# TensorE's loop written out, and g made first in its block, in an attention and feed-forward kernel

## The chip, the cores and the metric

The kernel runs on one core of a Trainium2 chip. The metric is the device time of one execution in microseconds (us). TensorE, VectorE, ScalarE, GpSimd and SyncE each run a program of their own and meet at semaphores.

## The reference

One layer: attention with low-rank projections, a residual and a layer norm, then a gated feed-forward with integer weights, a residual and a layer norm. There are 32 batches of 512 rows, 256 columns, 8 heads of 32, and a hidden width of 768.

```python
def _lowrank(xh, U, V, b):
    t = jnp.einsum('bshd,hrd->bshr', xh, V)
    return jnp.einsum('bshr,hdr->bshd', t, U) + b
q, k, v = (_lowrank(xh, U, V, b) for U, V, b in ...)
scores = jnp.einsum('bqhd,bkhd->bhqk', q, k) / DH ** 0.5
out = jnp.einsum('bhqk,bkhd->bqhd', jax.nn.softmax(scores, axis=-1), v)
x = _layernorm(x + out.reshape(b_, s_, D))
gate, up = jnp.einsum('bsd,hd->bsh', x, wg), jnp.einsum('bsd,hd->bsh', x, wu)
x = _layernorm(x + jnp.einsum('bsh,dh->bsd', jax.nn.silu(gate) * up, wd))
```

## The kernel before

The order of all work is written out by hand. Time is cut into steps, one for each batch (32) and five more to drain, and each step into 8 blocks, numbered 0 to 7. Every stage of a batch has a lag in blocks (LAG_G = 1, LAG_EXP = 8, LAG_FFN = 25 and so on), so that in one block the engines work on several batches at once. A batch is done in two halves of four heads; the first half meets a stage four blocks before the second. The function `blocks` of each engine lists what that engine does in a block, in order; the engines run through it at their own pace and wait for each other's semaphores.

For the change these stages matter. In blocks 1 and 5 TensorE makes g, the product of the transposed batch with the combined query and key weights (`make_g`, lines 572 to 582, three matmuls into the bank `ps_m`). ScalarE rounds it into `gt_hi` (`high_g`, line 797), VectorE takes the rest into `gt_lo` (`low_g`, line 997), and SyncE spreads both by DMA over `g_stack`, which the scores of two blocks later read. Later in the same block TensorE makes a small product into the same bank (`make_c`, lines 584 to 590), ScalarE copies it (`copy_c`, line 804), and TensorE then sums the probabilities in that bank (`prob_sums`, line 649). `misc_free` makes every user of `ps_m` wait until the user before it has been read: `make_c` waits for `gt_lo`, `prob_sums` for `copy_c`.

The feed-forward part (`half_ffn`) has a gate half after the first scores of a block and an up half at its end. ScalarE takes the tanh of the gate (`tanhs`, line 858), VectorE multiplies (`gate`, line 1052, and one block later `hidden`, line 1062), ScalarE rounds the product (`high_hidden`, line 865), and GpSimd takes the rest (`split_hidden`, line 449), which the down projection (line 712) reads. In block 1 of a step VectorE has `output` instead of `hidden`. All engines also do in each block: four matmuls of key scores (line 623) and four of scores (line 602) on TensorE, four exponentials on ScalarE (`exps`, line 824), four maxima on VectorE (`maxima`, line 1005), and sums of probability tiles on GpSimd (lines 415 and 419). GpSimd adds the residual (line 431) in block 4, and the scale of a layer norm (from line 435) in blocks 1 and 5, after VectorE's statistics (lines 1034 and 1040).

Each engine writes out its first steps and its last, and loops over those between. The loop of SyncE, GpSimd, ScalarE and VectorE holds 3 steps, TensorE's holds 12 and makes two trips, from step 8 to step 31.

Of the kernel before, what the change touches and what calls it, by code (L numbers as in the profile page):

```python
# [23 lines left out]
RING = 3  # L24
# [45 lines left out]
def build(nc, x, Uq, Vq, bq, Uk, Vk, bk, Uv, Vv, bv, w_gate, w_up, w_down, out):  # L70
    NB, SEQ, DIM = x.shape
# [12 lines left out]
    assert NG == 2 and KD == 2 and HT == 6 and NB >= 8  # L84
    PEEL = 4 + (NB - 4) % RING
    TRIPS = (NB - PEEL) // RING
    PE_PEEL = 4 + (NB - 4) % (4 * RING)
    PE_TRIPS = (NB - PE_PEEL) // (4 * RING)

    x_tiles = x.rearrange("b (p t) d -> b p t d", t=T)  # L90
    out_tiles = out.rearrange("b (p t) d -> b p t d", t=T)
# [8 lines left out]
    with ExitStack() as ctx:  # L100
# [385 lines left out]
        def _(pe):  # L486
# [85 lines left out]
            def make_g(s, i):  # L572
                b, g = at(s, i, LAG_G), i // 4
                if not b:
                    return
                if isinstance(b.n, int) and b.n == 0 and g == 0:
                    pe.wait_ge(prep_w, 1)
                wait(pe, g_in[1 - g], 64 * b.n + (64 if g else 0))
                misc_free(s, i, "g")
                mm(ps_m[:, 0, :], wg_hi[:, g, :], xt[:, 0, :], start=True, stop=False)  # L580
                mm(ps_m[:, 0, :], wg_lo[:, g, :], xt[:, 0, :], start=False, stop=False)
                mm(ps_m[:, 0, :], wg_hi[:, g, :], xt[:, 1, :], start=False, stop=True).then_inc(g_ready, 1)
# [31 lines left out]
            def key_scores(s, i, j):  # L614
                b = at(s, i, LAG_EXP)
                if not b:
                    return
                g, k = i // 4, i % 4
                if k == 0 and j == 0:
                    pe.wait_ge(neg_in[g], 32 * b.n + 32)  # L620
                wait(pe, exp_done, b.u(g) * (GH * T) + k * GH + j - 1)
                slot = slot_of(b, g, j)
                mm(ps_st[:, j % 2, :], k_stack[0:ROWS, slot, k * P:(k + 1) * P], g_stack[0:ROWS, slot, :],  # L623
                   start=True, stop=True).then_inc(st_ready, 1)
# [94 lines left out]
            def blocks(s, general):  # L719
                for i in range(BLOCKS):  # L720
                    key_scores(s, i, 0)
                    scores(s, i, 0)
                    if i % 4 == 3:
                        transpose_max(s, i)
                    half_ffn(s, i, 0, general)
                    if i % 4 == 1:
                        make_g(s, i)
                    key_scores(s, i, 1)
                    scores(s, i, 1)
                    if i % 4 == 0:  # L730
                        transpose_x(s, i)
                    if i % 4 == 2:
                        transpose_sums(s, i)
                    key_scores(s, i, 2)
                    scores(s, i, 2)
                    if i % 4 == 1:
                        make_c(s, i)
                    values(s, i)
                    if i % 4 == 1:
                        prob_sums(s, i)  # L740
                    if i == 7:
                        transpose_x1(s, i, 0)
                    if i == 0:
                        transpose_x1(s, i, 1)
                    key_scores(s, i, 3)
                    scores(s, i, 3)
                    half_ffn(s, i, 1, general)
                    if i % 4 == 3:
                        project(s, i)
                    number = s.c * BLOCKS + i  # L750
                    if s.trip is None and 1 <= number <= PREP_BANKS:
                        transpose_weights(number - 1)
                    if s.trip is None and number == PREP_BANKS + 4:
                        sum_low_weights()
# [5 lines left out]
            any_lo = pe.value_load(flag[0:1, 0:1].bitcast(I32))  # L760

            def rest(general):
                for s in range(2, PE_PEEL):
                    blocks(Step(s), general)
                with pe.Fori(0, PE_TRIPS) as trip:
                    rings = trip * 4
                    for c in range(4 * RING):
                        blocks(Step(PE_PEEL + c, rings), general)
                for s in range(NB, NB + 5):
                    blocks(Step(s), general)  # L770

            with pe.If(any_lo != 0):
                rest(True)
# [5 lines left out]
        def _(act):  # L779
# [73 lines left out]
            def tanhs(s, i):  # L853
                b, t = at(s, i, LAG_FFN), (i - LAG_FFN) % BLOCKS
                if b and t < HT:
                    act.wait_ge(gate_ready, b.n * HT + t + 1)
                    wait(act, hid_done, b.n * HT + t - 1)
                    nc.scalar.activation(tanh_g[:, t % 2, :], ps_f[:, 0, :], ACT.Tanh,  # L858
                                         scale=0.5 * QSCALE).then_inc(tanh_done, 1)
# [7 lines left out]
            def blocks(s):  # L867
                for i in range(BLOCKS):
                    exps(s, i, 0)
                    if i % 4 == 3:  # L870
                        high_neg(s, i)
                    tanhs(s, i)
                    if i % 4 == 1:
                        high_g(s, i)
                    exps(s, i, 1)
                    if i == 6 and (b := at(s, i, LAG_NORM)):
                        apply_norm(b, 0, range(2), x1_done)
                    if i == 2 and (b := at(s, i, LAG_NORM2)):
                        apply_norm(b, 1, range(2), y_done)
                    if i % 4 == 0:  # L880
                        high_x(s, i)
                    high_hidden(s, i)
                    exps(s, i, 2)
                    if i % 4 == 1:
                        copy_c(s, i)
                        copy_sums(s, i)
                    if i == 7:
                        high_x1(s, i, 0)
                    if i == 0:
                        high_x1(s, i, 1)  # L890
                    if i % 4 == 0:
                        copy_attention(s, i)
                    exps(s, i, 3)
                    if i == 6 and (b := at(s, i, LAG_NORM)):
                        apply_norm(b, 0, range(2, T), x1_done)
                    if i == 2 and (b := at(s, i, LAG_NORM2)):
                        apply_norm(b, 1, range(2, T), y_done)
                    number = s.c * BLOCKS + i
                    if s.trip is None and 1 <= number <= PREP_BANKS:
                        high_weights(number - 1)  # L900
# [12 lines left out]
        def _(dve):  # L913
# [157 lines left out]
            def blocks(s):  # L1071
                for i in range(BLOCKS):
                    maxima(s, i, 0)
                    if i % 4 == 3:
                        low_neg(s, i)
                    if i % 4 == 0:
                        scale_rows(s, i - 1)
                    hidden(s, i)
                    output(s, i)
                    if i % 4 == 1:  # L1080
                        low_g(s, i)
                    maxima(s, i, 1)
                    gate(s, i)
                    if i % 4 == 0:
                        low_x(s, i)
                    if i % 4 == 2:
                        invert_sums(s, i)
                    maxima(s, i, 2)
                    if i == 5 and (b := at(s, i, LAG_STAT)):
                        moments(b, 0, range(2, T), x1_summed, b.n + 1)  # L1090
                    if i == 1 and (b := at(s, i, LAG_STAT2)):
                        moments(b, 1, range(2, T), y_read, b.n * 2 + 2)
                    if i == 7:
                        low_x1(s, i, 0)
                    if i == 0:
                        low_x1(s, i, 1)
                    maxima(s, i, 3)
                    if i == 4 and (b := at(s, i, LAG_STAT - 1)):
                        moments(b, 0, range(2), x1_summed, b.n + 1)
                    if i == 0 and (b := at(s, i, LAG_STAT2 - 1)):  # L1100
                        moments(b, 1, range(2), y_read, b.n * 2 + 1)
                    number = s.c * BLOCKS + i
                    if s.trip is None and 1 <= number <= PREP_BANKS:
                        low_weights(number - 1)
                    if s.trip is None and number == PREP_BANKS + 2:
                        largest_low_weights()
                    if s.trip is None and number == PREP_BANKS + 5:
                        dve.wait_ge(flag_mm, 1)
                        v.tensor_copy(flag[:], ps_f[0:1, 0, 0:1]).then_inc(flag_done, 1)
# [30 lines left out]
```

## Time and profile before

| | |
|---|---|
| time, median of 3 runs | 1800.73 us (1800.39 to 1803.66) |
| the profiled execution | 1799.3 us, its span 1797.5 us |
| TensorE busy | 1680.3 us, 93% of the span |
| GpSimd busy | 1397.4 us, 78% |
| VectorE busy | 1258.9 us, 70% |
| ScalarE busy | 1122.2 us, 62% |
| mean granted TensorE clock | 0.983 |

The span runs from the first to the last instruction. Busy times overlap, since the engines work side by side, and matmuls are pipelined: the next one starts before the end that is shown for the one before. Starts of matmuls are therefore read rather than ends.

### The profile page before, as it was taken

To read this page: it belongs to the slowest core of one execution; us is meant where nothing else is said; L and a number is where in the kernel's file an instruction comes from. 1 tells how busy PE (TensorE), PEld (TensorE's weight loads), DVE (VectorE), ACT (ScalarE), POOL (GpSimd) and SP (SyncE) were. 2 spreads that over 40 slices of the span, in tenths; PEclk is the share of its full clock that TensorE was granted. 3 is DMA by queue.
4 is the path that set the end of the run, shared out by engine and by line. 5 is a ranking of instruction groups with operands and counts; after the bars stand their busy time and mean duration, and the time that the engine had idled before them with its cause. 6 is when DMAs were issued, how large, how long until landed. Compare 5 with 4: busy or idle time off the path is not lost.

```text
span 1797.5 us, 32753 instructions
## 1 busy us (share of the span) xinstructions
PE 1680.3 (93%) x9512; PEld 1089.5 (61%) x9512; DVE 1258.9 (70%) x2422; ACT 1122.2 (62%) x2122; POOL 1397.4 (78%) x903
## 2 busy tenths in 40 slices
PE   5777999999999999999999989999999999999986
PEld 4334666666666666666666656666666666666655
DVE  4655777777777777777777757777777777777643
ACT  0345667666666766666676656666666666666643
POOL 0247988888888888888988868988888888888882
PEclk9889999999999999999999999999999999999998
DMA  4554455445545544554455444455445545544200
GB/s 107 95 103 99 87 111 113 86 94 114 108 99 105 119 86 96 111 107 101 98 119 93 97 93 106 97 114 108 90 95 111 111 98 106 119 86 95 65 24 24
DMA packets 117123, 174.93 MB, mean 97 GB/s; under 512 B 18240, under 2 KB 54720, under 8 KB 116928
## 3 DMA queue, kind: packets, MB, share of 16 engines
q1 hardware_dynamic: 116928, 172.62, 46.7%
q8 instruction: 86, 1.41, 0.4%
q14 instruction: 109, 0.89, 0.2%
HBM read 53.02 MB, written 16.78 MB: 39 GB/s over the span
## 4 chain that ended last, share of the span: by engine, by line
PE 84%; DVE 5%; ACT 4%; issue 3%; POOL 3%; DMA 1%; SPq 0%; ACTq 0%; POOLq 0%; DVEq 0%
PE ps_f L698 18%; PE ps_pv L638 14%; PE ps_st L623 13%; PE ps_s L602 12%; PE ps_f L712 10%; PE ps_m L649 3%; PE ps_m L669 3%; DVE gt_lo L997 3%; ACT gt_hi L797 2%; PE ps_m L680 2%; PE ps_m L569 2%; PE ps_m L659 1%; PE ps_m L589 1%; ACT tanh_g L858 1%; POOL hid_lo L449 1%
## 5 line engine op out<-in xcount | busy, mean ns | idle before, releaser
L1005 DVE TENSOR_REDUCE row_neg<-ps_s 128x1 f32<-128x512 f32 x1024 | 694.4, 683 | 305.2 <-PE ps_s L602 297.9
L824 ACT ACTIVATE probs<-ps_st 128x512 f32<-128x512 f32 x1024 | 601.6, 600 | 305.4 <-PE ps_st L623 304.6
L419 POOL TENSOR_TENSOR tile_sum<-tile_sum,probs 128x1024 f32<-128x1024 f32 x256 | 608.2, 2392 | 4.0 <-ACT probs L824 4.0
L623 PE MATMUL ps_st<-g_stack,k_stack 100*128 100x512 f32 x1024 | 452.1, 442 | 4.7 <-issue 4.4
L602 PE MATMUL ps_s<-k_stack,g_stack 98*128 98x512 f32 x1024 | 415.5, 406 | 29.6 <-issue 14.1
L698 PE MATMUL ps_f<-x_t,gu_hi 128*128 128x512 f32 x1536 | 424.9, 399 | 5.7 <-DVE tanh_g L1052 3.1
L415 POOL TENSOR_TENSOR tile_sum<-probs 128x1024 f32<-128x1024 f32 x128 | 304.1, 2397 | 104.8 <-ACT probs L824 72.7
L698 PEld LDWEIGHTS ps_f<-x_t,gu_hi 128*128 128x128 f32 x1536 | 288.3, 190 | 82.5 <-DVE tanh_g L1052 6.3
L623 PEld LDWEIGHTS ps_st<-g_stack,k_stack 100*128 100x128 f32 x1024 | 195.3, 191 | 194.9 <-issue 138.0
L638 PE MATMUL ps_pv<-probs,x_v 128*32 128x512 f32 x2048 | 276.4, 612 | 0.0
L449 POOL TENSOR_TENSOR hid_lo<-hid,hid_hi 128x512 fp32r<-128x512 f32 x192 | 247.0, 1287 | 16.9 <-ACT hid_hi L865 15.1
L602 PEld LDWEIGHTS ps_s<-k_stack,g_stack 98*128 98x128 f32 x1024 | 198.3, 194 | 60.5 <-issue 24.2
L435 POOL TENSOR_TENSOR var_eps<-mean_var,eps 128x4 f32<-128x4 f32 x64 | 13.0, 203 | 262.6 <-DVE mean_var L1040 262.6
L712 PE MATMUL ps_f<-wd_hi,hid_hi 128*128 128x256 f32 x768 | 192.3, 289 | 5.5 <-POOL hid_lo L449 2.7
L712 PE MATMUL ps_f<-wd_hi,hid_lo 128*128 128x256 f32 x768 | 185.9, 281 | 0.0
L858 ACT ACTIVATE tanh_g<-ps_f 128x512 f32<-128x512 f32 x192 | 114.8, 598 | 97.9 <-PE ps_f L698 97.8
L712 PEld LDWEIGHTS ps_f<-wd_hi,hid_hi 128*128 128x128 f32 x768 | 146.7, 191 | 22.2 <-POOL hid_lo L449 11.6
L712 PEld LDWEIGHTS ps_f<-wd_hi,hid_lo 128*128 128x128 f32 x768 | 146.7, 191 | 2.6
L843 ACT ACTIVATE x<-x,shift,rstd 128x256 f32<-128x256 f32 x256 | 139.7, 602 | 12.2 <-POOL shift L444 12.2
L1052 DVE SCALAR_TENSOR_TENSOR tanh_g<-tanh_g,ps_f 128x512 f32<-128x512 f32 x192 | 130.2, 678 | 14.7 <-ACT tanh_g L858 14.7
L1062 DVE TENSOR_TENSOR hid<-tanh_g,ps_f 128x512 f32<-128x512 f32 x192 | 129.3, 673 | 6.4 <-PE ps_f L698 5.8
L865 ACT CAST hid_hi<-hid 128x512 fp32r<-128x512 f32 x192 | 118.0, 615 | 3.8 <-DVE hid L1062 3.8
(113 smaller groups left out, 1623.6 us busy)
## 6 DMA issues: line engine op xcount, KB each, us to landing
k_stack<-xt SPq DMA_DIRECT2D x256, 128.0 KB, 2.5
g_stack<-gt_hi SPq DMA_DIRECT2D x128, 256.0 KB
x_a<-in_L_attn_x SPq DMA_DIRECT2D x32, 512.0 KB, 7.7
k_stack<-xt SPq DMA_DIRECT2D x256, 64.0 KB, 2.1
g_stack<-gt_lo SPq DMA_DIRECT2D x64, 256.0 KB
x_v<-in_L_attn_x SPq DMA_DIRECT2D x64, 256.0 KB, 6.1
x_r<-in_L_attn_x SPq DMA_DIRECT2D x32, 512.0 KB, 6.7
out_x<-x SPq DMA_DIRECT2D x32, 512.0 KB, 2.7
```

Source lines behind the costliest of these rows:

```text
L415: nc.gpsimd.tensor_tensor(total, probs[:, (here - 1) % RING, heads, :], probs[:, here % RING, heads, :], ALU.add).then_inc(add_done, 1)
L419: nc.gpsimd.tensor_tensor(total, total, probs[:, here % RING, heads, :], ALU.add).then_inc(add_done, 1)
L449: nc.gpsimd.tensor_tensor(hid_lo[:, t, :], hid[:, t, :], hid_hi[:, t, :].bitcast(F32), ALU.subtract).then_inc(hlo_done, 1)
L602: mm(ps_s[:, q % 2, :], g_stack[0:NROW, slot, q * P:(q + 1) * P], k_stack[0:NROW, slot, :], start=True, stop=True).then_inc(s_ready, 1)
L623: mm(ps_st[:, j % 2, :], k_stack[0:ROWS, slot, k * P:(k + 1) * P], g_stack[0:ROWS, slot, :], start=True, stop=True).then_inc(st_ready, 1)
L638: last = mm(ps_pv[BLK * j:BLK * (j + 1), 0, :], x_v[:, k, h * DH:(h + 1) * DH], probs[:, here % RING, j, :], start=(k == 0), stop=(k == T ...
L698: last = mm(ps_f[:, w, :], weights[:, w, k, t * P:(t + 1) * P], x1_t[:, part, k, :], start=(n == 0 and k == 0), stop=(n == len(terms) - 1 ...
L712: last = mm(ps_f[:, pair, half * DIM:(half + 1) * DIM], part[:, k, t * P:(t + 1) * P], weights[:, k, :], start=(n == 0 and k == 0 and half ...
L824: nc.scalar.activation(probs[:, here % RING, j, :], ps_st[:, j % 2, :], ACT.Exp).then_inc(exp_done, 1)
L843: last = nc.scalar.activation(rows[:, t, :], rows[:, t, :], ACT.Identity, bias=shift[norm][:, t:t + 1], scale=rstd[norm][:, t:t + 1])
L858: nc.scalar.activation(tanh_g[:, t % 2, :], ps_f[:, 0, :], ACT.Tanh, scale=0.5 * QSCALE).then_inc(tanh_done, 1)
L1005: v.tensor_reduce(row_neg[:, g, j, q:q + 1], ps_s[:, q % 2, :], AX.X, ALU.max, negate=True).then_inc(max_done, 1)
```

## The change

TensorE's part after the first two steps becomes one run of written-out steps; the loops of the other engines stay. In blocks 1 and 5, `make_g` moves ahead of the gate half of the feed-forward on TensorE, `high_g` ahead of the tanh on ScalarE, and `low_g` ahead of `hidden` and `output` on VectorE. SyncE and GpSimd are left as they are.

```diff
-    PE_PEEL = 4 + (NB - 4) % (4 * RING)
-    PE_TRIPS = (NB - PE_PEEL) // (4 * RING)
...
@@ TensorE, blocks
                     if i % 4 == 3:
                         transpose_max(s, i)
-                    half_ffn(s, i, 0, general)
                     if i % 4 == 1:
                         make_g(s, i)
+                    half_ffn(s, i, 0, general)
                     key_scores(s, i, 1)
...
@@ TensorE
             def rest(general):
-                for s in range(2, PE_PEEL):
-                    blocks(Step(s), general)
-                with pe.Fori(0, PE_TRIPS) as trip:
-                    rings = trip * 4
-                    for c in range(4 * RING):
-                        blocks(Step(PE_PEEL + c, rings), general)
-                for s in range(NB, NB + 5):
+                for s in range(2, NB + 5):
                     blocks(Step(s), general)
...
@@ ScalarE, blocks
                     if i % 4 == 3:
                         high_neg(s, i)
-                    tanhs(s, i)
                     if i % 4 == 1:
                         high_g(s, i)
+                    tanhs(s, i)
                     exps(s, i, 1)
...
@@ VectorE, blocks
                     if i % 4 == 0:
                         scale_rows(s, i - 1)
+                    if i % 4 == 1:
+                        low_g(s, i)
                     hidden(s, i)
                     output(s, i)
-                    if i % 4 == 1:
-                        low_g(s, i)
                     maxima(s, i, 1)
```

## Rows read from the trace of the kernel before

**Rows 1.** The page's chain that ended last, share of the span by line.

```profile
PE ps_f L698 18%; PE ps_pv L638 14%; PE ps_st L623 13%; PE ps_s L602 12%; PE ps_f L712 10%; PE ps_m L649 3%; PE ps_m L669 3%; DVE gt_lo L997 3%; ACT gt_hi L797 2%; PE ps_m L680 2%; PE ps_m L569 2%; PE ps_m L659 1%; PE ps_m L589 1%; ACT tanh_g L858 1%; POOL hid_lo L449 1%
```

**Rows 2.** TensorE's waits: who, for whom, us in total, times, longest.

```profile
PE ps_m L589 <- DVE gt_lo L997: 39.5, 64, 1.6
```

**Rows 3.** TensorE's timeline in a block 5: start, duration, what [idle before].

```profile
924.81 0.40 PE L623 MATMUL ps_st<-g_stack,k_stack 100*128 100x512 f32 x1
...
925.28 1.09 PE L698 MATMUL ps_f<-x_t,gu_hi 128*128 128x512 f32 x4
...
926.66 0.39 PE L582 MATMUL ps_m<-xt,wg_hi 128*128 128x512 f32 x1
...
927.59 0.40 PE L602 MATMUL ps_s<-k_stack,g_stack 98*128 98x512 f32 x1
928.62 0.40 PE L589 MATMUL ps_m<-xt,wc_both 128*8 128x512 f32 x1 [0.62 <-DVE gt_lo L997]
...
930.10 1.06 PE L649 MATMUL ps_m<-tile_sum,sum_into 128*32 128x512 f32 x8
```

**Rows 4.** TensorE's timeline, first matmul of g in block 1, six steps.

```profile
328.98 0.39 PE L580 MATMUL ps_m<-xt,wg_hi 128*128 128x512 f32 x1
...
380.97 0.39 PE L580 MATMUL ps_m<-xt,wg_hi 128*128 128x512 f32 x1
...
433.24 0.39 PE L580 MATMUL ps_m<-xt,wg_hi 128*128 128x512 f32 x1
...
953.41 0.39 PE L580 MATMUL ps_m<-xt,wg_hi 128*128 128x512 f32 x1
...
1005.34 0.39 PE L580 MATMUL ps_m<-xt,wg_hi 128*128 128x512 f32 x1
...
1065.13 0.39 PE L580 MATMUL ps_m<-xt,wg_hi 128*128 128x512 f32 x1
```

**Rows 5.** TensorE's timeline, the first matmul of step 20.

```profile
1051.84 0.49 PE L623 MATMUL ps_st<-g_stack,k_stack 100*128 100x512 f32 x1 [2.44 <-issue]
```

**Rows 6.** ScalarE's timeline in the same block 5.

```profile
925.39 0.60 ACT L824 ACTIVATE probs<-ps_st 128x512 f32<-128x512 f32 x1 [0.80 <-PE ps_st L623]
926.41 0.60 ACT L858 ACTIVATE tanh_g<-ps_f 128x512 f32<-128x512 f32 x1 [0.41 <-PE ps_f L698]
927.09 0.69 ACT L797 ACTIVATE gt_hi<-ps_m,a 128x512 fp32r<-128x512 f32 x1
...
928.15 0.62 ACT L865 CAST hid_hi<-hid 128x512 fp32r<-128x512 f32 x1
928.66 0.61 ACT L824 ACTIVATE probs<-ps_st 128x512 f32<-128x512 f32 x1
929.28 0.68 ACT L804 ACTIVATE c_rows<-ps_m,c 8x512 fp32r<-8x512 f32 x1
```

**Rows 7.** VectorE's timeline in the same block 5.

```profile
925.22 0.75 DVE L1034 BATCH_NORM_STATS2 stats<-x 128x6 f32<-128x256 f32 x2 [0.45 <-POOL x L431]
925.89 0.67 DVE L1005 TENSOR_REDUCE row_neg<-ps_s 128x1 f32<-128x512 f32 x1
926.48 0.68 DVE L1062 TENSOR_TENSOR hid<-tanh_g,ps_f 128x512 f32<-128x512 f32 x1
927.81 0.75 DVE L997 SCALAR_TENSOR_TENSOR gt_lo<-ps_m,a,gt_hi 128x512 fp32r<-128x512 f32 x1 [0.65 <-ACT gt_hi L797]
```

**Rows 8.** ScalarE's timeline, the copy of c in a block 1.

```profile
956.47 0.68 ACT L804 ACTIVATE c_rows<-ps_m,c 8x512 fp32r<-8x512 f32 x1 [0.53 <-PE ps_m L590]
```

**Rows 9.** GpSimd's timeline, the variance of the same block 5.

```profile
931.63 0.20 POOL L435 TENSOR_TENSOR var_eps<-mean_var,eps 128x4 f32<-128x4 f32 x1 [1.50 <-DVE mean_var L1040]
```

**Rows 10.** TensorE's weight loads, the first of line 712's up half in block 7.

```profile
942.91 0.19 PEld L712 LDWEIGHTS ps_f<-wd_hi,hid_hi 128*128 128x128 f32 x1 [0.25 <-POOL hid_lo L449]
```

**Rows 11.** The chain in order of time: line 712 in blocks 7 and 0.

```profile
943.10 1.49 PE ps_f L712 x12
...
945.99 1.37 PE ps_f L712 x12
```

## The prediction

> **What bounds the kernel now.** I read the chain of work that ended last first, by line: nearly all of it is TensorE's matmul lines, and the only other entries of weight are VectorE's `gt_lo` (3%) and ScalarE's `gt_hi` (2%) [rows 1]. So TensorE's program sets the time, and its stalls are what can be won. The list of waits names one large steady one: 64 times, once in each `make_c`, TensorE stands before line 589 until `gt_lo` is written [rows 2]. The reader should then look at one block in TensorE's timeline [rows 3]. Matmuls of 512 columns follow each other every 0.23 us (six from 925.28 to 926.66 take 1.38). The last `scores` of that row starts at 927.59, so `make_c` could start at 927.59 + 0.23 = 927.82, and starts at 928.62: a stall of 0.80 us. The 39.5 us in the list is less than 64 x 0.80 because it counts only idle time after the modelled end of the matmul before.
>
> The second stall is TensorE's loop. The first matmul of `make_g` in block 1 is a good clock of one step [rows 4]: 953.41 to 1005.34 is 51.93 us, but 1005.34 to 1065.13 is 59.79. In that interval, at 1051.84, TensorE waits 2.44 us for nothing the profile shows ("issue") [rows 5]; step 20 begins there, where the loop of 12 steps turns back. It turns back once (steps 8 to 31, two trips).
>
> **What each part removes and moves.** Times below are counted from the block's first matmul, 924.81 in [rows 3], which I call 0; 928.62 is then 3.81.
>
> *The loop.* 59.79 - 51.93 = 7.86 us lie in the one turn back, including whatever the clock loses after it. A program without loop has no such turn. Does written-out code cost anything of its own? Up to step 7 the program is already written out: from step 6 to 7, 328.98 to 380.97, is 51.99. Of three steps in a row inside the loop two take about 51.9 and one 52.27 (as 380.97 to 433.24, where the loop is entered) [rows 4], 52.04 on average. So the two forms run alike, and entering the loop costs nothing beyond the 0.3 that recurs in every third step. I take 7.8. The Trainium skill (Runtime: NRT & Kernel Launch, Instruction fetch mechanics) says a taken branch to code outside the window that was fetched ahead stalls until it is fetched; the trace agrees, with 59.79 us in the step of the turn and 51.99 in a written-out one. Another page of the Trainium skill (Advanced Engine Details and Errata, Control Flow Timing) gives about 0.05 us for a branch; by that alone the turn would be worth 0.1 and the sum would lose 7.7 us, and the row at 1051.84 speaks against it.
>
> *`make_g` ahead of `half_ffn` on TensorE.* In blocks 1 and 5 the three matmuls of g move ahead of four feed-forward matmuls, 4 x 0.23 = 0.92 us. The third ended at 1.85 + 0.39 = 2.24 and now ends at 1.32. Before step 3 there is no feed-forward work in these blocks and nothing moves, and g is made until step 31: the edit acts in 29 steps, two blocks each. Its input and the bank it writes are free in time: in block 1 it waits for `low_x1`, two instructions of about 0.7 us behind a transpose in block 0, and between that transpose and g TensorE still has four score matmuls of 0.23 and twelve feed-forward ones in 1.37 [rows 11], 2.3 us. The order of banks does not change.
>
> *`high_g` and `low_g`.* ScalarE's first exponential starts at 0.58 and ends at 1.18 [rows 6], so `gt_hi` can start at 1.35 (0.04 after g, as now) and ends at 2.05. VectorE's first maximum starts at 1.08 (925.89) behind the statistics that waited for GpSimd's residual [rows 7]; the next instruction can follow 0.59 later. So `gt_lo` runs from 2.07 to 2.82, and `make_c`, which wants to start at 3.02, no longer waits: 0.80 us won there in both blocks.
>
> *What is late next.* Behind `make_c` stand `values` and then `prob_sums`, which uses the same bank and waits for `copy_c`. Today it starts at 5.29 (930.10), 1.48 after `make_c`; unstalled it would be 4.50. Here the two blocks differ.
> In block 1 ScalarE's order becomes `gt_hi`, tanh, two exponentials, `copy_c`. The tanh now has to wait for feed-forward matmuls that start at 5 x 0.23 = 1.15 and end at 1.15 + 1.09 = 2.24, and starts near 2.33; instructions follow each other in 0.49 (928.66 less 928.15 is 0.51; 0.58 behind `gt_hi`), so `copy_c` starts at 2.33 + 3 x 0.49 = 3.80 and ends at 4.48 (0.68). `prob_sums` follows at 4.53 to 4.62: saving about 0.70 of the 0.80. Today ScalarE waited 0.53 us at this place [rows 8], so it had the slack that is used up. Upper bound 0.79; if each instruction takes its full 0.60 instead of 0.49, `copy_c` ends at 4.8 and 0.44 is left.
> In block 5 `high_hidden` stands between the two exponentials, and it needs `hidden`, which VectorE now does after `gt_lo`: `hidden` went from 926.48 (1.67) to 2.07 + 0.67 = 2.74 and ends at 3.42. Then the cast at 3.46, the exponential at 3.97, `copy_c` at 4.46 to 5.14, `prob_sums` at 5.19 to 5.30. That is where it stands today. The wait has moved from `make_c` to `prob_sums`, and block 5 saves about 0.05 (bounds -0.08 and 0.12). Sum: 29 x 0.70 + 29 x 0.05 = 21.8 us.
>
> *GpSimd.* Its residual, on which the statistics of block 5 wait, comes at the end of an unbroken run that starts with the variance of block 1. That start moves up by about 0.35 (VectorE no longer idles as long before `gt_lo`), TensorE's block by 0.70, so the residual is 0.35 later against block 5: the first maximum starts at 1.43 and `gt_lo` can still start at 2.07. This just fits. Later, the variance of block 5 waits for VectorE (931.63, with 1.50 idle [rows 9]), whose last statistics end about 0.35 earlier against the block than now: its second maximum starts at 2.74 + 0.59 = 3.33 instead of 3.67 (0.67 after `gt_lo`), and all behind it moves along [rows 7]. GpSimd works without a break from there to the `hid_lo` for which the first weight load of line 712 waits at 942.91, 0.25 us [rows 10]; this ends up 0.3 earlier, and the load no longer waits. The wait costs each step about 0.12 (those twelve matmuls take 1.49 us, and 1.37 where nothing is late [rows 11]). In every third step GpSimd's own loop turns, and I put the 0.34 more of those steps down to the same place: the largest part, say 0.25, goes too. Worth 29 x 0.12 + 9 x 0.25 = 5.7; since it hangs on several small margins I take 4.
>
> **Sum.** 7.8 + 21.8 + 4 = 33.6 us. The profiled execution (1799.3 with a span of 1797.5) would come to 1765.7; the median of the runs lies 1.4 above it, so the forecast is 1767. Bounds of the terms: the least is 7.8 + 29 x 0.44 - 29 x 0.08 + 0 = 18.2 (1782.5), the most 7.8 + 29 x 0.79 + 29 x 0.12 + 5.7 = 39.9 (1761).
>
> **Rivals.**
> (a) Both stalls vanish wholly: `prob_sums` in block 5 is not held by `copy_c`. For it: the list shows no wait there today. Against: ScalarE's order is fixed, and the chain `gt_hi`, `gt_lo`, `hidden`, cast, exponential, `copy_c` has no gap. 58 x 0.80 + 7.8 = 54, so 1747; GpSimd's `hid_lo` would then take some back. 10%.
> (b) The stall moves to `prob_sums` in both blocks, and only the loop is won: 1793. For it: ScalarE's tanh now starts late in block 1 too. Against: ScalarE's 0.53 idle there [rows 8]. 6%.
> (c) The change does not do what it says: the stall at 1051.84 is not the turn's but one of reading on in a long program, and comes back somewhere in the written-out code; g is won as forecast: 1767 + 7.8 = 1775. For it: "issue" names no cause [rows 5]. Against: the written-out step of 51.99 [rows 4] has none. 6%. (The figure of the Trainium skill's Advanced Engine Details and Errata above would make this likelier.)
> (d) Slower. In block 5 everything up to `prob_sums` hangs one to one on VectorE's first maximum, which stands behind statistics waiting for GpSimd's residual. If that residual comes more than about 1.2 us (33.6 / 29) later than I reckon, the step is longer than today; one GpSimd addition out of place is 2.4 us and gives 1767 + 29 x 2.4 = 1837. Against: GpSimd still idles 1.50 us at each variance of block 5 [rows 9]. 4%.
>
> **Chances.** My forecast, within its bounds, 74%. A range from 1750 to 1784 holds it, (c) and the part of (a) in which GpSimd takes some back, and leaves (b), (d) and the rest of (a), less than 2 in 10, outside. About 0.2% (3.6 us) is what a measurement can tell from no change. All cases but (d) and a small share of unforeseen cancellation are faster by more: faster 0.94, same 0.02, slower 0.04.
>
> **What would show it.** Right: no step of 59.8 us; steps of about 51.1; no wait for `gt_lo` before line 589; a new wait for `c_rows` before line 649, of about 0.8 us in block 5 and at most 0.15 in block 1; no wait for `hid_lo` at line 712. Wrong: sums in block 5 unstalled (a), stalled in block 1 as well (b), a long "issue" gap anywhere past step 4 (c), `row_neg` or `gt_lo` late behind line 431 (d).

## The result, and the profile after

The changed kernel takes 1777.3 us (median; 1775.5 to 1777.8), against 1800.6 before. The ratio over all runs is 0.9865, with a 95% interval from 0.9848 to 0.9882. By the medians 23.3 us are won where 33.6 were forecast, inside the stated bounds (1761 to 1782.5). The profiled execution has a span of 1773.7 us.

TensorE's waits in the changed kernel (who, for whom, us in total, times, longest) answer to [rows 2]. Line 587 is the old 589, line 647 the old 649:

```profile
PE ps_m L647 <- ACT c_rows L796: 18.4, 29, 0.6
...
PE ps_m L567 <- DVE x L1017: 4.8, 11, 1.0
PE ps_m L587 <- DVE gt_lo L989: 4.2, 6, 1.6
```

The 64 waits for `gt_lo` are down to 6, and 29 new ones for `c_rows` stand in front of the sums, one in block 5 of each step from 3 to 31. TensorE's timeline in a block 5 (answers to [rows 3]) and in the block 1 that follows shows both:

```profile
968.24 0.39 PE L621 MATMUL ps_st<-g_stack,k_stack 100*128 100x512 f32 x1
...
969.18 0.39 PE L580 MATMUL ps_m<-xt,wg_hi 128*128 128x512 f32 x1
...
971.26 0.40 PE L587 MATMUL ps_m<-xt,wc_both 128*8 128x512 f32 x1
...
973.53 1.06 PE L647 MATMUL ps_m<-tile_sum,sum_into 128*32 128x512 f32 x8 [0.63 <-ACT c_rows L796]
...
995.49 0.40 PE L621 MATMUL ps_st<-g_stack,k_stack 100*128 100x512 f32 x1
...
998.53 0.40 PE L587 MATMUL ps_m<-xt,wc_both 128*8 128x512 f32 x1
...
1000.13 1.07 PE L647 MATMUL ps_m<-tile_sum,sum_into 128*32 128x512 f32 x8
```

In block 5 `make_c` starts at 3.02 of the block, without a wait, and the sums at 5.29, where they stood before. In block 1 they start at 4.64. The chain behind it is seen in ScalarE's timeline of the same block 5 (answers to [rows 6]):

```profile
969.61 0.69 ACT L789 ACTIVATE gt_hi<-ps_m,a 128x512 fp32r<-128x512 f32 x1 [0.19 <-PE ps_m L580]
...
971.71 0.62 ACT L857 CAST hid_hi<-hid 128x512 fp32r<-128x512 f32 x1
972.23 0.59 ACT L816 ACTIVATE probs<-ps_st 128x512 f32<-128x512 f32 x1
972.72 0.66 ACT L796 ACTIVATE c_rows<-ps_m,c 8x512 fp32r<-8x512 f32 x1
```

and in VectorE's (answers to [rows 7]):

```profile
969.01 0.75 DVE L1026 BATCH_NORM_STATS2 stats<-x 128x6 f32<-128x256 f32 x2 [0.81 <-POOL x L429]
969.68 0.68 DVE L997 TENSOR_REDUCE row_neg<-ps_s 128x1 f32<-128x512 f32 x1
970.33 0.75 DVE L989 SCALAR_TENSOR_TENSOR gt_lo<-ps_m,a,gt_hi 128x512 fp32r<-128x512 f32 x1
971.00 0.68 DVE L1054 TENSOR_TENSOR hid<-tanh_g,ps_f 128x512 f32<-128x512 f32 x1
```

`gt_lo` at 2.09, `hidden` at 2.76, the cast at 3.47, the exponential at 3.99, the copy of c from 4.48 to 5.14: the trade was forecast to 0.03 us.

To see where the rest lies I measured each block from the first key-score matmul of one block to that of the next, and took the mean over 27 steps (from step 4 or 5 on, which differ by 0.01 at most). In the kernels that keep TensorE's loop, the loop's one turn back is taken out of blocks 7 and 0 (7.9 us before, 7.6 in the run with g alone). Blocks 2, 3, 4 and 6 differ by at most 0.03 in all of them.

| kernel | median us | block 0 | block 1 | block 5 | block 7 | step |
|---|---|---|---|---|---|---|
| before, without the turn | 1800.6 | 6.82 | 7.79 | 7.79 | 7.28 | 52.01 |
| changed | 1777.3 | 6.95 | 7.13 | 7.79 | 7.32 | 51.49 |
| written out only | 1795.3 | 6.94 | 7.79 | 7.79 | 7.29 | 52.12 |
| g first only, without the turn | 1783.3 | 6.88 | 7.13 | 7.79 | 7.38 | 51.48 |
| waits swapped | 1770.1 | 6.89 | 7.05 | 7.72 | 7.29 | 51.25 |
| cast late in block 5 | 1765.8 | 6.94 | 7.13 | 7.03 | 7.85 | 51.26 |
| hidden first in block 5 | 1770.7 | 6.95 | 7.13 | 7.56 | 7.30 | 51.25 |
| cast early in block 7 | 1774.0 | 6.96 | 7.14 | 7.79 | 7.17 | 51.39 |
| VectorE written out | 1773.1 | 6.82 | 7.13 | 7.80 | 7.30 | 51.36 |
| all together | 1752.9 | 6.75 | 7.05 | 6.98 | 7.64 | 50.73 |

29 x (52.01 - 51.49) + 7.9 = 23.0 us, against 23.3 measured, so the table holds the whole gain: 0.66 us a step in block 1, nothing in block 5, the turn, and a loss of 0.13 in block 0 and 0.04 in block 7. The blocks come from one profiled execution of each kernel. Where two medians lie within a few us of each other, as those of the last three single edits and of the changed kernel do, it is the blocks that tell the kernels apart.

### The profile page after: what moved, and what is told of

It is laid out like the page before. It is cut to its first block, busy times and chain, and to the rows that moved or that the text cites. A ratio compares the mean times of both kernels' runs of the same rounds, so it can differ in the third digit from the quotient of the medians.

```text
span 1773.7 us, 31624 instructions
## 1 busy us (share of the span) xinstructions
PE 1675.9 (94%) x9512; PEld 1090.9 (62%) x9512; DVE 1256.5 (71%) x2422; ACT 1117.8 (63%) x2122; POOL 1397.3 (79%) x903
## 4 chain that ended last, share of the span: by engine, by line
PE 56%; issue 16%; POOL 12%; ACT 7%; DVE 6%; DMA 1%; SPq 1%; POOLq 0%; DVEq 0%; ACTq 0%
PE ps_f L696 10%; PE ps_st L621 9%; PE ps_f L710 9%; PE ps_s L600 8%; PE ps_pv L636 8%; POOL tile_sum L417 4%; POOL x L429 4%; PE ps_m L647 4%; ACT probs L816 3%; POOL hid_lo L447 3%; PE ps_m L678 2%; DVE row_neg L997 2%; ACT x L835 1%; PE ps_m L667 1%; DVE hid L1054 1%
## 5 line engine op out<-in xcount | busy, mean ns | idle before, releaser
L710 PEld LDWEIGHTS ps_f<-wd_hi,hid_hi 128*128 128x128 f32 x768 | 146.0, 190 | 18.3 <-POOL hid_lo L447 10.1
```

The lines of the kernel that those rows point to most:

```text
L710: last = mm(ps_f[:, pair, half * DIM:(half + 1) * DIM], part[:, k, t * P:(t + 1) * P], weights[:, k, :], start=(n == 0 and k == 0 and half ...
```

## The experiments

My theory after the result had four parts: the loop's turn is gone; block 1 keeps its gain; block 5 only trades one wait for another; and small losses elsewhere, whose places the table shows, eat what I had put down to GpSimd. The rival was that GpSimd sets the step by now, since the chain of the changed kernel has 12% of it, and that the wait at the sums is only where this shows. The runs of the kernel before that were timed beside these had medians of 1800.4 (first four) and 1799.9 (last four).

**Written out only.** The kernel before, with this alone:

```diff
-                for s in range(2, PE_PEEL):
-                    blocks(Step(s), general)
-                with pe.Fori(0, PE_TRIPS) as trip:
...
+                for s in range(2, NB + 5):
+                    blocks(Step(s), general)
```

> The kernel before with TensorE's loop written out and nothing else. My theory: only the turn of the loop goes, 7.9 us, and the order of g has no part in it: 1800.6 - 7.9 = 1792.7. A second theory, from blocks 0 of the trace before (6.81 to 6.82 us in its written-out steps, 6.73 to 6.76 in the loop): written-out steps cost 0.07 us each, so 24 of them give back 1.7 us: 1794.4, with block 0 at 6.82 in every step. Rival: the stall at the turn comes back elsewhere, 1800.

Measured 1795.3, ratio 0.9962 (0.9950 to 0.9975). TensorE's timeline around the place of the turn (first matmul of g in blocks 1, steps 18 to 20) has no gap, where [rows 4] has 59.79 us:

```profile
956.39 0.39 PE L580 MATMUL ps_m<-xt,wg_hi 128*128 128x512 f32 x1
...
1008.36 0.39 PE L580 MATMUL ps_m<-xt,wg_hi 128*128 128x512 f32 x1
...
1060.67 0.39 PE L580 MATMUL ps_m<-xt,wg_hi 128*128 128x512 f32 x1
```

51.97 and 52.31. The rival that the stall comes back elsewhere falls. What the turn was made of shows in the kernel before. Besides the gap of [rows 5] there is a second one, before the next weights:

```profile
1054.74 0.58 PE L712 MATMUL ps_f<-wd_hi,hid_hi 128*128 128x256 f32 x1 [2.19 <-issue]
```

From 1053.9 to 1060.7, beginning inside the second gap, the granted clock was 0.5 (1.2 GHz), where it was 1.0 (2.4 GHz) before and after. Two gaps of 4.6 us together and this slow stretch make up the 7.9.

They do not come out whole. The medians give 5.1. The interval alone (4.5 to 9.0 us) would allow all of it, but the table has the step 0.11 longer, all in block 0. There the median is 6.83, as the second theory said (6.76 before): 6.82 instead of 6.75 on average in the 16 loop steps in which VectorE's own loop does not turn. In the eight in which it does, it is 7.22 instead of 7.01 (step 20, the turn's own, left out), which no theory had. 16 x 0.08 + 8 x 0.21 = 3.0, and 7.9 less that is 4.9.

**g first only.** The changed kernel with TensorE's loop put back, as the first diff above read backwards.

> The new order of g with TensorE's loop kept. My theory: block 1 takes 7.13 us (7.79 before), block 5 stays at 7.79, one step is 7.9 us longer: 1777.3 + 7.9 = 1785.2. If written-out waits cost something where TensorE really waits (blocks 0 and 5), the 24 steps in the loop are 0.07 to 0.16 shorter each: 1781.3 to 1783.5, with block 5 at 7.70. Rival: the gain is all the loop's, 1800.

Measured 1783.3, ratio 0.9906 (0.9890 to 0.9923). The two parts add up: by the medians, 17.1 us of g and 5.1 of the loop are 22.2, against 23.3 together. Block 1 is 7.13 and the median block 0 is 6.78. But block 5 stays at 7.79, not 7.70: at the sums the loop's form is no better, only in block 0.

**Waits swapped.** Where TensorE waits for two semaphores before one matmul, the order in which the two waits are written:

```diff
-                pe.wait_ge(add_done, b.u(g) * (2 * (T - 1)) + 2 * (T - 1))
                 misc_free(s, i, "sum")
+                pe.wait_ge(add_done, b.u(g) * (2 * (T - 1)) + 2 * (T - 1))
...
-                pe.wait_ge(x1_done, b.n + 1)
                 misc_free(s, i, "x1t")
+                pe.wait_ge(x1_done, b.n + 1)
```

> The changed kernel, with the two waits of prob_sums and of transpose_x1 in the other order. If the 0.15 us between the end of the copy and the matmul that waited for it (0.06 at make_c, which has one wait) comes from which of the two waits is the late one, block 0 goes from 6.83 to 6.75 and block 5 from 7.79 to 7.70: 29 x 0.16 = 4.6 us, 1772.7. Rival: the order of waits is nothing, 1777.3.

Measured 1770.1, ratio 0.9832 (0.9815 to 0.9848). ScalarE's timeline of this kernel, the copy of c in a block 5:

```profile
969.82 0.66 ACT L796 ACTIVATE c_rows<-ps_m,c 8x512 fp32r<-8x512 f32 x1
```

and TensorE's, the sums behind it:

```profile
970.54 1.07 PE L647 MATMUL ps_m<-tile_sum,sum_into 128*32 128x512 f32 x8 [0.56 <-ACT c_rows L796]
```

970.48 to 970.54 is 0.06 us; in the changed kernel it was 0.15 (972.72 + 0.66 = 973.38 to 973.53). In every step from 4 to 30 it is 0.05 to 0.07 here, in blocks 1 and 5, and 0.14 or 0.15 there. Blocks 0, 1 and 5 are each 0.06 to 0.09 shorter. With the late semaphore waited for first, the program written out is as short in block 0 (median 6.76) as the loop was.

**Cast late in block 5.** ScalarE's cast of the hidden tile behind the copy of c:

```diff
-                    high_hidden(s, i)
+                    if i != 5:
+                        high_hidden(s, i)
                     exps(s, i, 2)
                     if i % 4 == 1:
                         copy_c(s, i)
+                        if i == 5:
+                            high_hidden(s, i)
                         copy_sums(s, i)
```

> The changed kernel, with ScalarE's cast of the hidden tile in block 5 moved behind the copy of c. My theory (the stall moved to prob_sums, through hidden, cast, exponential, copy): the copy of c starts at about 3.8 in the block instead of 4.5, prob_sums waits at most 0.15, block 5 falls from 7.79 to about 7.1; GpSimd's hid_lo, which does not move up, then holds line 710 in block 7 by about 0.35. Net 0.3 a step, 1777.3 - 9 = 1768, 1757 if hid_lo holds nothing. Rival: GpSimd sets the step (its residual holds VectorE before gt_lo in block 5): 1777, with the wait merely elsewhere.

Measured 1765.8, ratio 0.9805 (0.9788 to 0.9821). Block 5 falls to 7.03: the wait at the sums was ScalarE's order, since the cast alone was moved. But of the 0.76 us block 7 takes back 0.53. TensorE's weight loads in that kernel show one reason:

```profile
981.85 0.19 PEld L710 LDWEIGHTS ps_f<-wd_hi,hid_hi 128*128 128x128 f32 x1 [0.53 <-POOL hid_lo L447]
```

So the rival was wrong on the cause and right on what comes next: line 710 waits half a microsecond for GpSimd as soon as block 5 is short, where it waited 0.23 before. In the 14 shorter blocks 7 (7.65 to 7.72) this wait sets the length. In the 13 others (7.76 to 8.56) there is a second reason: TensorE's first scores start 0.61 to 1.46 us into the block instead of 0.24. They read the g that SyncE spreads from block 5 on, and by the landings in the trace the last of its transfers is there 0.06 us before their weights are loaded. With block 5 shorter, it lands after block 7 has begun in all 27 steps; in the changed kernel it does so in five.

**Hidden first in block 5.** VectorE does `hidden` ahead of `low_g` again, in block 5 only.

```diff
-                    if i % 4 == 1:
+                    if i == 1:
                         low_g(s, i)
                     hidden(s, i)
                     output(s, i)
+                    if i == 5:
+                        low_g(s, i)
```

> The changed kernel, with VectorE's hidden ahead of low_g again in block 5 (block 1 as changed). My theory: gt_lo starts 0.55 later (2.63 in the block), make_c waits about 0.4 again, but the cast no longer waits for hidden, so the copy of c ends near 4.95 and prob_sums starts near 5.10 instead of 5.29: block 5 about 7.6, 29 x 0.19 = 5.5 us, 1772. Rival: VectorE's order has no part in what holds prob_sums in block 5: 7.79 and 1777.

Measured 1770.7, ratio 0.9838 (0.9821 to 0.9854), and block 5 is 7.56. The same trade, undone at another link: the waits for `gt_lo` are back (34 of them, 10.1 us in all), and the sums still start earlier.

**Cast early in block 7.** This asks why line 710 (old 712) still waits for `hid_lo`. In the changed kernel, GpSimd's timeline (answers to [rows 9]):

```profile
974.74 0.20 POOL L433 TENSOR_TENSOR var_eps<-mean_var,eps 128x4 f32<-128x4 f32 x1 [0.92 <-DVE mean_var L1032]
...
985.00 1.28 POOL L447 TENSOR_TENSOR hid_lo<-hid,hid_hi 128x512 fp32r<-128x512 f32 x1 [0.26 <-ACT hid_hi L857]
```

and TensorE's weight loads (answers to [rows 10]):

```profile
986.33 0.19 PEld L710 LDWEIGHTS ps_f<-wd_hi,hid_hi 128*128 128x128 f32 x1 [0.23 <-POOL hid_lo L447]
```

GpSimd is 0.26 early and idles until ScalarE has cast the tile. The edit puts the cast one exponential earlier:

```diff
                     tanhs(s, i)
+                    if i == 7:
+                        high_hidden(s, i)
                     exps(s, i, 1)
...
-                    high_hidden(s, i)
+                    if i != 7:
+                        high_hidden(s, i)
                     exps(s, i, 2)
```

> The changed kernel, with ScalarE's cast of the hidden tile in block 7 one exponential earlier. My theory: GpSimd's split in block 7, which the trace shows idle 0.26 us for this cast, starts 0.26 earlier, the weight load of line 710 no longer waits, and block 7 falls from 7.28 to about 7.20: 2 to 3 us, 1775. Rival: GpSimd itself is the late one there, and nothing changes (1777.3).

Measured 1774.0, ratio 0.9859 (0.9843 to 0.9876). The median block 7 is 7.16, where it was 7.28 in the changed kernel: ScalarE's order was what held it. GpSimd's idle time is gone from its timeline:

```profile
983.77 1.26 POOL L447 TENSOR_TENSOR hid_lo<-hid,hid_hi 128x512 fp32r<-128x512 f32 x1
```

The odd long blocks 7 of the changed kernel are another matter: five of 27, from 7.36 to 7.83. In all five the first scores start late, at 0.31 to 0.75 of the block instead of 0.24. SyncE's timeline in step 13 of the changed kernel:

```profile
710.99 1.45 SPq L331 DMA_DIRECT2D k_stack<-xt  x1
```

and TensorE's weight load for the first scores of block 7:

```profile
723.96 0.19 PEld L600 LDWEIGHTS ps_s<-k_stack,g_stack 98*128 98x128 f32 x1 [0.75 <-issue]
```

SyncE issues eight transfers of k and then four of g, one after the other, about 0.6 us each. In these five steps one issue of k took 1.02 to 1.66, so g was issued and landed late. None was late in the profiled execution of this edit, where block 7 is 7.24 at most. This is not shown to be the cast's doing, and about 0.06 of the 0.15 us between the two means comes from it.

**VectorE written out.** The changed kernel, with VectorE's three-step loop written out as TensorE's was.

```diff
-            for s in range(PEEL):
-                blocks(Step(s))
-            with dve.Fori(0, TRIPS) as trip:
...
+            for s in range(NB + 5):
+                blocks(Step(s))
```

> The changed kernel, with VectorE's loop written out too. My theory: the 0.35 to 0.5 us more of block 0 in every third step is VectorE's loop turning (its first maximum of block 0 starts 0.8 us after its scores there), so block 0 is 6.83 in every step: 9 x 0.37 = 3.3 us, 1774. Rival, the reason given in the prediction: it is GpSimd's loop, and every third step stays longer (1777.3).

Measured 1773.1, ratio 0.9850 (0.9828 to 0.9872). Block 0 is 6.81 to 6.83 in every step. In the changed kernel, every third block 0 takes 7.2 to 7.4. VectorE's timeline of the changed kernel, the first maximum of such a block:

```profile
577.52 0.69 DVE L997 TENSOR_REDUCE row_neg<-ps_s 128x1 f32<-128x512 f32 x1 [2.11 <-PE ps_s L600]
```

and TensorE's, the scores that it reads and the transposes after them:

```profile
576.32 0.40 PE L600 MATMUL ps_s<-k_stack,g_stack 98*128 98x512 f32 x1
...
578.95 0.63 PE L567 MATMUL ps_m<-ident,x_a 128*128 128x128 f32 x4 [0.38 <-DVE x L1017]
```

The maximum starts 0.80 us after its scores end (576.32 + 0.40), and the transposes, which use the bank that VectorE empties next, are late. With the loop written out the same maximum starts 0.04 after its scores (575.82 + 0.41). VectorE's timeline of that kernel:

```profile
576.27 0.69 DVE L997 TENSOR_REDUCE row_neg<-ps_s 128x1 f32<-128x512 f32 x1 [1.43 <-PE ps_s L600]
```

and TensorE's, where the transposes no longer wait:

```profile
575.82 0.41 PE L600 MATMUL ps_s<-k_stack,g_stack 98*128 98x512 f32 x1
...
577.91 0.60 PE L567 MATMUL ps_m<-ident,x_a 128*128 128x128 f32 x4
```

**All together.** Waits swapped, both casts moved, VectorE written out, and one edit more, against the chain that block 7 waits for: VectorE's statistics of block 5 go ahead of a gate and a maximum.

```diff
                     maxima(s, i, 1)
+                    if i == 5 and (b := at(s, i, LAG_STAT)):
+                        moments(b, 0, range(2, T), x1_summed, b.n + 1)
                     gate(s, i)
```

(and away from behind `maxima(s, i, 2)`)

> All edits that helped, together: waits swapped, casts moved in blocks 5 and 7, VectorE written out, and VectorE's statistics of block 5 one gate and one maximum earlier, so that GpSimd's chain to line 710 starts 0.9 earlier. My theory: block 0 6.75, block 1 7.05, block 5 6.95, block 7 7.2 to 7.4, a step of 50.2 to 50.5: 1777.3 - 29 x 1.1 = 1745. Rival: GpSimd sets the step by now, and no step gets below the 51.0 of the kernel with the late cast: 1762.

Measured 1752.9, ratio 0.9738 (0.9719 to 0.9757), below both kernels, and 8 us above what I expected. Blocks 0, 1 and 5 are as expected; block 7 is 7.64 instead of 7.2 to 7.4. GpSimd's timeline, from the split before the variance of a block 5 to the split of block 7:

```profile
963.49 1.28 POOL L447 TENSOR_TENSOR hid_lo<-hid,hid_hi 128x512 fp32r<-128x512 f32 x1 [0.59 <-ACT hid_hi L857]
964.73 0.20 POOL L433 TENSOR_TENSOR var_eps<-mean_var,eps 128x4 f32<-128x4 f32 x1
...
974.66 1.29 POOL L447 TENSOR_TENSOR hid_lo<-hid,hid_hi 128x512 fp32r<-128x512 f32 x1
```

and TensorE's weight loads, of the first scores of block 7 and behind the split:

```profile
971.17 0.19 PEld L600 LDWEIGHTS ps_s<-k_stack,g_stack 98*128 98x128 f32 x1 [0.39 <-issue]
...
976.00 0.19 PEld L710 LDWEIGHTS ps_f<-wd_hi,hid_hi 128*128 128x128 f32 x1 [0.24 <-POOL hid_lo L447]
```

GpSimd no longer idles before the variance, nor before the split of block 7, and line 710 waits all the same. Two things hold block 7 now. GpSimd idles 0.59 us one split earlier, for the cast that this kernel puts late, and from there to the split of block 7 it works without a break above 0.08 in the step shown. And SyncE's transfers of g land after the block has begun in all 27 steps; in seven of them line 710 does not wait for GpSimd at all, among them the longest (8.21 to 8.41). What block 7 would be with only one of the two was not tried. So the rival is right in part: GpSimd is one of the bounds, but the step does get below its 51.0, to 50.73.

## Why the prediction was right, and where it missed

*What bounds the kernel.* Right: TensorE's two stalls, and both are gone from where they were.

*The loop, 7.8 us.* The turn cost what the rows said (59.79 less 51.93) and nothing like it comes back, so the long stall was the turn's, in two gaps and a stretch at the lower clock. The term was mis-sized all the same: the medians give 5.1 with the loop alone. The step that failed is "so the two forms run alike". I compared whole steps (51.99 against a mean of 52.04), and the mean hid that the loop's steps with no other turn in them are shorter. Block by block, block 0 is 6.82 written out and 6.75 in the loop where VectorE does not turn, which gives back about 1.3 us, and 7.22 against 7.01 where it does, another 1.7. The swapped waits took the first away (6.76). Why the second grew is not shown; it is 7.19 in the run with g alone too, which keeps the loop. The 0.05 us of the Trainium skill (Advanced Engine Details and Errata, Control Flow Timing) cannot be the price of this turn, which took 7.9. The rule of the Trainium skill (Runtime: NRT & Kernel Launch, Instruction fetch mechanics), that a taken branch out of the fetched window stalls, fits the two gaps at the turn and none with the program written out; that it was fetching which filled them is not shown.

*Block 1, 0.70 us a step.* Right, with 0.66. The sums start at 4.64 of the block; I had 4.53 to 4.62. That is just past the late end of my range.

*Block 5, 0.05 a step.* Right, with 0.00, and by the mechanism given: the runs with the cast late and with `hidden` first each loosen one link and shorten the block by 0.76 and 0.23. What I did not know is that 0.09 us of the way from the copy to the sums is due to the order of two waits.

*GpSimd, 4 us.* Wrong, the largest single part of the miss. The residual came later as worked out (a wait of 0.81 in place of 0.45), `gt_lo` still started in time, and GpSimd's chain was early at the split in block 7. Two steps failed. "The load no longer waits": the split also needs ScalarE's cast, which stands behind an exponential that TensorE's key scores release, and sits at the same place in the block as before; I had not looked whether GpSimd's start fell together with the end of a second input. And "I put the 0.34 more of those steps down to the same place": nearly all that every third step has more lies in block 0 (7.05 against 6.75 before; 7.32 against 7.26 in block 7), and in the changed kernel it goes with VectorE's turn, not GpSimd's. Instead of 4 us won, blocks 0 and 7 lost 0.17 a step, 4.6 us over 27 steps. In block 0 it is 3.5, of which about 1.3 is the first part counted above; in block 7 it is 1.1, where five blocks wait for the transfers of g and none did before.

*Sum.* 7.9 (turn) + 29 x 0.66 (block 1) - 4.6 (blocks 0 and 7) = 22.4, against 23.3. My lower bound had GpSimd at 0 and no loss in blocks 0 and 7. That the time stayed inside the bounds is partly luck: block 1 came out near the top of its range (0.66 of 0.44 to 0.79) and paid for losses that no term allowed for.

*The rivals.* (a) did not happen, for the reason given against it. That the list shows no wait there before was no support for it: in blocks 1 and 5 of that kernel too the sums start 0.14 us after the copy ends, in every step from 4 to 30, and the list counts only idle time after the modelled end of the matmul before. With the reason removed (cast late) block 7 did take most back, for GpSimd's split and for the transfers of g, which the prediction does not name. (b) and (c) fell: in block 1 the sums are only 0.11 us later behind `make_c` than before, and the program written out has no long gap. (d) fell: the residual, on which it rested, had been placed to within 0.02 us at `gt_lo`.

## What to carry to other kernels

When a wait is removed from a fixed order of work, follow each engine's list down to the next user of the same buffer: what moved up has pushed something back, and here one block of two gave everything back a few instructions later. Follow the DMA queue too: a block that gets shorter reaches its next transfer sooner, and a cast put late for one engine can make another wait (GpSimd, 0.59 us). Before writing a gain on a late engine, check whether its start coincides with the end of another input too. Compare the two forms of a program block by block rather than by whole steps, since a mean over steps hid 0.07 us in one place and 0.2 in another.

## What the runs showed that I had not expected

Where a matmul has two waits, their order counts: 0.15 us from the end of the copy to the matmul where the late semaphore is the second of the two, 0.06 where it is the first. In three blocks of a step that was worth 7.2 us of 1777 by the medians. Why it is so was not tried.

Each of the five odd long blocks 7 of the changed kernel follows a transfer of k that took SyncE 1.02 to 1.66 us to issue, where most take about 0.6. What makes an issue long was not looked into.

A turn of VectorE's three-step loop made its next instruction start 0.80 us after its input instead of 0.04 (in the block shown), and it cost TensorE 0.35 to 0.55 us, every third step, through a bank that VectorE empties.
